# Layer 0 in token halves, and reciprocals by ScalarE's logarithm and exponential, in a four-layer recurrent mixer with experts

**Trace summary.** The page is one execution under the profiler, slowest core; times in us unless marked ns, Lnnn a source line. Parts: engine busy times, 40 slices in busy tenths (PEclk is TensorE's granted clock), DMA queues, the critical chain, the costliest instruction groups (busy, mean ns, idle before and its releaser), DMA issues. The chain is left out here.

```text
span 690.0 us, 9713 instructions
## 1 busy us (share of the span) xinstructions
PE 582.2 (84%) x2528; PEld 419.6 (61%) x2528; DVE 514.6 (75%) x1005; ACT 287.7 (42%) x586; POOL 289.4 (42%) x264
## 2 busy tenths in 40 slices
PE   0665699998799987889979997999999999889980
PEld 0445244466566665545546446899878779778960
DVE  5999599966799997659996512777766767667728
ACT  4125100144323334433333121677666667566710
POOL 2980032351354552325420575377333335336530
PEclk9775699979999999899998999899999999999995
DMA  8990011120101101011121393699999999999534
GB/s 289 341 342 8 0 32 30 32 72 21 46 24 46 37 10 47 0 32 46 30 70 68 127 291 116 190 313 299 302 288 288 287 292 295 277 280 282 164 127 178
DMA packets 63500, 103.84 MB, mean 150 GB/s; under 512 B 10309, under 2 KB 35722, under 8 KB 63320
## 3 DMA queue, kind: packets, MB, share of 16 engines
q1 hardware_dynamic: 45032, 82.24, 39.2%
q10 hardware_dynamic: 12512, 12.44, 6.6%
q0 software_dynamic: 5904, 8.56, 3.9%
HBM read 81.18 MB, written 29.74 MB: 161 GB/s over the span
## 5 line engine op out<-in xcount | busy, mean ns | idle before, releaser
L1090 POOL DMA_INDIRECT y_out<-scanbuf,arena x91 | 112.2, 1233 | 125.7 <-ACT scanbuf L965 102.1
L1508 DVE TENSOR_TENSOR w_lo<-arena,w_hi 128x704 fp32r<-128x704 f32 x91 | 81.3, 893 | 59.5 <-ACT w_hi L936 59.5
L936 ACT CAST w_hi<-arena 128x704 fp32r<-128x704 f32 x91 | 71.1, 781 | 33.3 <-DMA arena<-in_w 30.7
L674 PE MATMUL ps_acc<-w_hi,xg_hi 128*128 128x352 f32 x182 | 67.0, 368 | 11.3 <-DVE w_lo L1508 6.9
L1006 POOL TENSOR_TENSOR scanbuf<-scanbuf,now_n 128x256 f32<-128x256 f32 x24 | 24.4, 1018 | 98.1 <-DVE scanbuf L1171 98.1
L476 PE MATMUL ps_acc<-work,wring 128*128 128x512 f32 x128 | 59.8, 613 | 0.4 <-DMA wring<-in_we 0.4
L674 PE MATMUL ps_acc<-w_hi,xg_lo 128*128 128x352 f32 x182 | 59.2, 325 | 0.0
L674 PE MATMUL ps_acc<-w_lo,xg_hi 128*128 128x352 f32 x182 | 59.2, 325 | 0.0
L1189 DVE RECIPROCAL scanbuf<-scanbuf 128x256 f32<-128x256 f32 x32 | 56.0, 1751 | 0.8
L1160 DVE TENSOR_TENSOR_SCAN scanbuf<-decay,arena 128x256 f32<-128x256 f32 (+1 forms) x64 | 52.6, 863 | 0.3 <-issue 0.2
L1171 DVE TENSOR_TENSOR_SCAN scanbuf<-decay,scanbuf 128x256 f32<-128x256 f32 x64 | 47.5, 774 | 7.0 <-ACT scanbuf L749 7.0
(11 more groups left out here) (221 smaller groups left out, 1326.2 us busy)
## 6 DMA issues: line engine op xcount, KB each, us to landing
arena<-in_w SPq DMA_DIRECT2D x91, 352.0 KB
arena<-in_w SPq DMA_DIRECT2D x91, 160.0 KB
xs<-zrow SPq DMA_DIRECT2D x4, 3036.0 KB, 23.1
arena<-xs ACTq DMA_DIRECT2D x46, 264.0 KB, 8.2
wring<-in_w_l SPq DMA_DIRECT2D x11, 384.0 KB, 3.0
arena<-y_out SPq DMA_DIRECT2D x8, 512.0 KB, 6.5
wring<-in_w_l SPq DMA_DIRECT2D x10, 256.0 KB, 2.7
arena<-in_w_sh SPq DMA_DIRECT2D x1, 2304.0 KB, 8.5
```

Source lines behind the costliest of these rows:

```text
L674: last = mm(gu_bank[r % 2], x, w, start=(c == 0 and n == 0), stop=(c == KC - 1 and n == 2))
L936: nc.scalar.copy(w13_hi[:, r % 2, :], w13[r]).then_inc(wt_hi, 1)
L1090: nc.gpsimd.indirect_dma_start(y_out, bass.IndirectOffsetOnAxis(ap=xg[:, j % XRING, C:C + 1].bitcast(I32), axis=0), o3[:, j % ORING, :], N ...
L1508: v.tensor_tensor(w13_lo[:, r % 2, :], w13[r], w13_hi[:, r % 2, :].bitcast(F32), ALU.subtract).then_inc(wt_lo, 1)
```

**Starting point.**

| | before |
|---|---|
| median of 3 runs | 690.93 us |
| lowest to highest | 686.2 to 692.72 us |
| profiled execution: its own time | 691.82 us |
| profiled execution: span of the trace | 690.0 us |
| TensorE busy in the span | 582.2 us (84%) |
| VectorE busy | 514.6 us (75%) |
| ScalarE busy | 287.7 us (42%) |
| GpSimd busy | 289.4 us (42%) |

**Computes.**

```python
ek = exp(min(k, 30)); ekv = ek * v              # k and v are the same side input, in every layer
nf, df = scan forward  (a = a * decay + ekv,  b = b * decay + ek)
nb, db = scan backward (the same)
euk = exp(min(u + k, 30))
num = nf + nb - ekv + euk * v
den = df + db - ek + euk
y   = sigmoid(x) * num / max(den, 1e-8) * (0.8 + 0.2 * tf)
x   = x + experts(y)
# layer 0's experts: top 2 of 8 by a router, softmax over the two logits,
# out = sum over e of gate[e] * (y @ We[e] + be[e])
```

**Patch.**

- Layer 0's segments are taken in the order of the token halves (`ORDER`), its expert units too: all eight experts for the first 512 tokens, then all eight for the second. Each expert's weights are loaded once for each half. The first half is routed before the last segments are divided.
- The reciprocal of a segment in layers 0 and 1 becomes exp(-ln(den)) on ScalarE, and one Newton step on VectorE: a product, and a pass (den*s - 2)*s; the sign goes into `tfneg8`.
- The table set that holds both functions is loaded by explicit instructions. The sigmoids of layer 0 come before its scales, the gates of layer 0 are made from an exponential with a small reciprocal on VectorE.
- The split of the biases into three bf16 parts moves from VectorE to GpSimd.

```diff
+LOG_EXP_SET = 6
+ORDER = [cc * B + 2 * hh + b for hh in range(2) for cc in range(KC) for b in range(2)]
...
-        f0, f1, f2 = Ffn("f0", E), Ffn("f1", CH1), Ffn("f2", CH2)
+        f0, f1, f2 = Ffn("f0", E, [(e, h) for h in range(2) for e in range(E)]), Ffn("f1", CH1), Ffn("f2", CH2)
...
-            for j in range(E):
-                if j >= 2:
-                    sp.wait_ge(f0.h_used, f0.free(j - 2))
-                sp.dma_start(wring[:, j % 2, 0:KC * C], t["we"][j * P:(j + 1) * P, :]).then_inc(f0.w_in[j % 2], 16)
+            for q, (e, h) in enumerate(f0.order):
+                if q >= 2:
+                    sp.wait_ge(f0.h_used, q - 1)
+                sp.dma_start(wring[:, q % 2, 0:KC * C], t["we"][e * P:(e + 1) * P, :]).then_inc(f0.w_in[q % 2], 16)
...
+            for g in range(5):
+                add_terms(g)
+            pe.wait_ge(in_const, 16 * 11)
+            router(0, routers[:, 0], E, 0, logit_bank[0])
+            add_terms(5)
+            add_terms(6)
+            turn_gates(0, 0)
+            pe.wait_ge(gT_ready, 1)
+            spread(f0, 0, *f0.order[0])
+            add_bias(0, 0, 0, True)
+            for q in range(2 * E):
+                if q + 1 < 2 * E:
+                    spread(f0, q + 1, *f0.order[q + 1])
+                unit0(q)
+                if q == 0:
+                    add_terms(7)
+                elif q == 2:
+                    router(0, routers[:, 0], E, 1, logit_bank[1])
+                elif q == 4:
+                    turn_gates(0, 1)
+                elif q == 6:
+                    add_bias(0, 0, 1, True)
...
+            def seed_of(l, s):
+                g = SEGS * l + s
+                act.wait_ge(den_ready, g + 1)
+                fn(seed[:, s % 2, :], rden[:, s % 2, :], ACT.Ln).then_inc(seeded, 1)
+                act.wait_ge(seeded, 2 * g + 1)
+                fn(seed[:, s % 2, :], seed[:, s % 2, :], ACT.Exp, scale=-1.0).then_inc(seeded, 1)
...
+            for h in range(2):
+                input_sigmoid(0, h)
+            log_exp_tables("I-900002")
             act.wait_ge(gain_ready, 1)
             scale(0, 0, 0)
+            exp_euk(0)
             scale(0, 1, 1)
...
+            for s in range(6):
+                seed_of(0, s)
+                if s >= 3:
+                    exp_euk(s - 2)
+                scale(0, s + 2, s % 2)
+            gate_exp(1, 0)
             copy_gT(0, 0)
+            seed_of(0, 6)
+            seed_of(0, 7)
...
             for l in range(1, LAYERS):
                 exponent(l)
+            pool.wait_ge(bias_in, 16 * 6)
+            for n in range(3):
+                if n:
+                    own_wait(bias_step, 2 * n - 1)
+                    tt(biasr[:, :, :], (bias if n == 1 else biasr)[:, :, :], biasp[:, :, n - 1],
+                       ALU.subtract).then_inc(bias_step, 1)
+                    own_wait(bias_step, 2 * n)
+                ins = nc.gpsimd.tensor_copy(biasp[:, :, n], (biasr if n else bias)[:, :, :])
+                ins.then_inc(bias_step if n < 2 else bias_split, 1)
...
+            def below(l, s):
...
+                v.tensor_scalar(rden[:, s % 2, :], terms_of(l, s)[1], 1e-8, None, ALU.max).then_inc(den_ready, 1)
+            def divided(l, s):
...
+                v.tensor_tensor(rden[:, par, :], rden[:, par, :], seed[:, par, :], ALU.mult).then_inc(m_step, 1)
+                dve.wait_ge(m_step, QUOT * g + 1)
+                v.scalar_tensor_tensor(rden[:, par, :], rden[:, par, :], 2.0, seed[:, par, :],
+                                       ALU.subtract, ALU.mult).then_inc(m_step, 1)
+                dve.wait_ge(m_step, QUOT * g + 2)
+                v.scalar_tensor_tensor(seg(mix, ORDER[s]), terms_of(l, s)[0], tfneg8[:, ORDER[s]:ORDER[s] + 1],
+                                       rden[:, par, :], ALU.mult, ALU.mult).then_inc(m_step, 1)
...
+            forward(0, 0, 0)
+            for s in range(6):
+                if s == 0:
+                    backward(0, 0, 0)
+                    dve.wait_ge(ekv_ready, 1)
+                    forward(0, 1, 1)
+                    continue
+                sweep(0, s)
+                if s >= 2:
+                    divided(0, s - 2)
+                if s == 5:
+                    y_mult(0, 0)
+                below(0, s - 1)
+            sweep(0, 6)
+            divided(0, 4)
+            below(0, 5)
...
+            route_top2(0, 0, 2)
+            sweep(0, 7)
+            weigh0(0)
+            divided(0, 5)
+            below(0, 6)
+            weigh0(1)
+            divided(0, 6)
+            below(0, 7)
+            weigh0(2)
+            for l in range(1, LAYERS):
+                decays(l)
+            divided(0, 7)
+            y_mult(0, 1)
+            weigh0(3)
+            forward(1, 0, 0)
+            weigh0(4)
+            sweep(1, 0)
...
+            route_top2(0, 1, 4)
+            weigh0(5)
+            below(1, 0)
+            weigh0(6)
+            sweep(1, 1)
+            divided(1, 0)
...
+            weigh0(15)
+            below(1, 7)
             x_add(f0, 1)
+            divided(1, 7)
```

More of the change, by code:

```diff
@@ L24 @@
 LAYERS = 4
+LOG_EXP_SET = 6
+FWDS = 2
+BACKS = 2
 SEGS = KC * B
@@ L109, in build @@
         now_n = sb("now_n", [P, T])
+        seed = sb("seed", [P, 2, T])
+        tfneg8 = sb("tfneg8", [P, SEGS])
         routers = sb("routers", [P, 3, KC, E])
@@ L193, in build, with ps_mix @@
         out_bank = [ps_g, ps_u, ps_w, ps_m]
-        def ps_mix(s, par):
-            return ([ps_w, ps_m] if isinstance(s, int) and s >= SEGS - 2 else [ps_g, ps_u])[par]
+        def ps_mix(par):
+            return [ps_g, ps_u][par]
         ps_gates = [ps_w[:, :].bitcast(BF16), ps_m[:, :].bitcast(BF16)]
@@ L211, in build @@
         sum_step, m_step, gain_ready = sem("sum_step"), sem("m_step"), sem("gain_ready")
+        den_ready, seeded = sem("den_ready"), sem("seeded")
         x_upd, y_sig, y_ready = sem("x_upd"), sem("y_sig"), sem("y_ready")
@@ L215, in build @@
         dve_step = sem("dve_step")
-        bias_in, bias_split = sem("bias_in"), sem("bias_split")
+        bias_in, bias_split, bias_step = sem("bias_in"), sem("bias_split"), sem("bias_step")
         exp_in, exp_out = sem("exp_in"), sem("exp_out")
@@ L221, in build, with __init__ @@
         class Ffn:
-            def __init__(self, name, chunks):
+            def __init__(self, name, chunks, order=None):
                 self.n = chunks
-                self.order = unit_order(chunks)
+                self.order = order or unit_order(chunks)
                 self.at = {unit: q for q, unit in enumerate(self.order)}
@@ L440, in spread, with add_terms, unit0 @@
                 mm(ps_w[:, :], sel[:, row, :], gT[:, h * HALF:(h + 1) * HALF], start=True, stop=True).then_inc(f.w_done, 1)
-            def add_terms(g, par):
-                if not (isinstance(g, int) and not 2 <= g < SEGS - 2):
+            def add_terms(g):
+                if g >= 2:
                     pe.wait_ge(m_step, QUOT * (g - 1))
-                for side, now in enumerate((seg(eukv, g), seg(euk[:, 0], g))):
-                    pe.wait_ge(back_step, 2 * g + side + 1)
+                for side, now in enumerate((seg(eukv, ORDER[g]), seg(euk[:, 0], ORDER[g]))):
+                    pe.wait_ge(back_step, BACKS * g + (side + 1 if BACKS == 2 else 1))
                     if side == 0:
                         pe.wait_ge(sum_step, NOWS * g + NOWS)
-                    for n, term in enumerate((both[:, par, side, :], now)):
-                        last = mm(ps_mix(g, par)[:, side * T:(side + 1) * T], ident[:, :], term,
+                    for n, term in enumerate((both[:, g % 2, side, :], now)):
+                        last = mm(ps_mix(g % 2)[:, side * T:(side + 1) * T], ident[:, :], term,
                                   start=(n == 0), stop=(n == 1))
                 last.then_inc(sum0, 1)
[L455 to L472, removed]
+            def unit0(q):
+                e, h = f0.order[q]
+                pe.wait_ge(f0.w_in[q % 2], 16 * (q // 2) + 16)
                 pe.wait_ge(f0.h_ready, q + 1)
@@ L475, in _ @@
                     for k in range(KC):
-                        last = mm(quarter(ps_acc, c, h), wring[:, e % 2, k * C + c * P:k * C + (c + 1) * P],
+                        last = mm(quarter(ps_acc, c, h), wring[:, q % 2, k * C + c * P:k * C + (c + 1) * P],
                                   hid0[:, q % 2, k, :], start=False, stop=(k == KC - 1 and e == E - 1))
                 last.then_inc(f0.h_used, 1)
+            for g in range(5):
[20 more added lines that the diff above has]
+                    add_bias(0, 0, 1, True)
             def project(f, l, ps, off, q):
@@ L722, in _, with log_exp_tables @@
             fn = nc.scalar.activation
+            def log_exp_tables(name):
+                nc.scalar.add_instruction(mybir.InstLoadActFuncSet(
+                    act_func_set_id=LOG_EXP_SET, name=name, engine=mybir.EngineType.Activation))
             act.wait_ge(tf_sum, 1)
```

(132 more changed lines are left out.)

13 lines of the change are left out of this document (1 added, 12 removed).

**Effect.** The kernel now needs 1.2% more time.

The changed kernel takes 698.16 us (median of 4 runs, 695.3 to 698.71), the kernel before 690.34 us (4 runs): a ratio of 1.0115, with a 95% interval of 1.0072 to 1.0157. It is slower, where 679 us was forecast. The profiled execution took 697.92 us for a span of 696.1 us.

A forecast was written before the change was run, and what follows sets the result against it. VectorE was to bound until about 60 us, then run nearly level with TensorE under layer 0's units; first unit 16 to 18 us earlier, units grown to about 71 us, last sum 12 us earlier: 679 us, from 670 to 687.

The forecast's parts named there:

- Where VectorE bounds: VectorE bounds until about 60 us, then a routing stretch, then layer 0's sixteen expert units with VectorE and TensorE nearly level.
- Some 0.9 us saved in each of 16 segments, 14 us of VectorE.: Division: reciprocal of 1.75 us replaced by a product, about half of 0.71 us, and a pass of 0.48 us.
- The first unit at 59 to 61 us: Start of layer 0's expert units: 59 to 61 us instead of 77.05 us, 16 to 18 us earlier.
- the exponentials of layer 3 would hold the first gates: ScalarE's queue before the first unit: it must do layer 3's exponentials before serving layer 0's first gates; no separate size given.
- The units in about 71 us: Layer 0's sixteen units: VectorE about 68 us; TensorE 65.6 us plus router and slow clock, about 71 us; last sum near 131 us.
- The token halves: First half of tokens routed after about six segments instead of eight; by the rows the first weighting could follow near 53 us.
- The strongest way to slower: ScalarE, GpSimd, VectorE orders lock step; first unit at 70 us, units wait on seeds or weights: 692 us; slower by over 1%: 0.05.

**Why the prediction was wrong.**

The main cause of the loss is that the exchange of the reciprocal, which was to free 14 us of VectorE, freed almost none of its time and made it wait more. Up to the end of layer 0's experts VectorE was busy for 121.99 us, before for 123.62 us, and idle for 26.73 us, before for 19.05 us. In layer 1 the three passes of a division (a product, the Newton step, the product with the numerator) read two tiles each from SBUF, run beside GpSimd's additions of the present token's terms and take about double their time there; the reciprocal that they replace was not slowed. With these additions cut to 8 of 256 columns the changed kernel drew level with the kernel before (689.97 us, a ratio of 0.9997 with an interval of 0.9964 to 1.0029), so without the collisions the whole loss is gone, though not the forecast gain reached. The runs in order, by their traces (us):

| kernel | first weighting | last sum | VectorE busy up to it | idle |
|---|---|---|---|---|
| before | 75.40 | 142.67 | 123.62 | 19.05 |
| token halves alone, reciprocals kept | 61.94 | 145.31 | 123.90 | 21.41 |
| halves, exchange in layer 0 alone | 65.14 | 147.15 | 120.75 | 26.40 |
| the change: exchange in both layers | 65.84 | 148.72 | 121.99 | 26.73 |
| the change, layer 1's divisions one place later | 65.29 | 141.00 | 117.06 | 23.94 |
| the change, GpSimd's additions of layer 1 cut | 65.72 | 139.96 | 113.65 | 26.31 |

So the exchange in layer 0 freed 3.2 us of VectorE and cost 5.0 us of waiting; in layer 1 it freed nothing, and VectorE worked 1.2 us more. The kernel with the exchange in layer 0 alone took 696.32 us, the one without it 691.6 us, the change 698.16 us.

- *Where VectorE bounds.* The forecast had VectorE bind first and then run nearly level with TensorE under the units. Right in the main: VectorE's time set the units' pace, and more so than before. With the token halves the late units took one segment of layer 1 each, about 6 us on VectorE, while TensorE needs 3.6 us for a unit and 0.4 us to spread its gate; it waited for VectorE's weighting products up to 3.39 us. Two late units ran at a lower granted clock (4.97 us at 0.72 and 5.29 us at 0.68), but the unit behind each waited for VectorE even so.
- *"Some 0.9 us saved in each of 16 segments, 14 us of VectorE."* This step failed. I priced the new passes by rows taken where GpSimd stood still: half of a 0.71 us product, and 0.48 us. They do cost 0.42 + 0.42 + 0.48 us when nothing else runs. Beside GpSimd's additions in layer 1 they cost 0.88 + 0.83 + 0.83 us, more than the 1.75 + 0.48 us that they replaced. Up to the last sum: 28.0 us of reciprocals gone, 20.7 us of new passes, 2.3 us more for the last product (10.2 for 7.9 us), 4.5 us more for the scans (47.8 for 43.3 us), together 0.5 us less, and that with one division left for after the sum. Of the dearer scans 2.6 us are there with the halves alone (45.9 us).
- *Cross-checks of this step.* With GpSimd's additions cut to 8 columns the changed kernel took 689.97 us, 8 us less; the kernel before with the same cut 688.81 us, a ratio of 0.9981 with an interval that holds 1. GpSimd's work cost the new passes their gain and cost the old order nothing that could be measured; there TensorE ran the units without a gap, so time freed on VectorE could hardly have shown. With the additions left as they are and layer 1's divisions moved behind the next weighting product, the kernel took 691.69 us (a ratio of 1.0021, where the change has 1.0115). VectorE's passes account for 4.9 of the 7.7 us by which its last sum came earlier; the rest is a wait for the last unit that the moved division fills.
- *The first unit at 59 to 61 us.* It came at 68.58 us, and here a second step failed: the forecast gave the logarithms and exponentials in ScalarE's queue no time. They stood ahead of the scales, and VectorE waited 4.7 us for these (0.24 us in the kernel before in this stretch, 0.9 us with the halves alone). I had said that the exponentials of layer 3 would hold the first gates, and VectorE did wait 1.9 us there; with the reciprocals kept, these exponentials stood at the same place and held nothing, because no logarithm waited for VectorE ahead of them. It is the order of ScalarE's queue that counts and not that it is busy for 42% of the span. With the reciprocal back in both layers the first weighting came 3.9 us earlier, at 61.94 instead of 65.84 us. With the exponents taken off GpSimd as well as the additions it came only 1.9 us earlier, so for the start ScalarE's queue weighs more than GpSimd. No run changed the order of that queue alone.
- *The units in about 71 us.* They took 80.1 us (68.58 to 148.72 us). I had 68 us of VectorE's work; from the first weighting on it was 72.16 us in 82.88 us, and the rest were waits and gaps, among them 3.65 us for the last unit, behind which nothing was left to do.
- *The token halves.* They do bring the first weighting 13.5 us forward when they stand alone (61.94 for 75.40 us), but the last sum came at 145.31 instead of 142.67 us, and the kernel took 691.6 us, a ratio of 1.0046 (1.0006 to 1.0087): work that was done ahead of the units is now done under them, on the engine that bounds them. VectorE's total stayed the same, and the wait for the last unit grew from 0.74 to 3.65 us, which is about as much as the last sum came later. Starting earlier was worth nothing.
- *The strongest way to slower.* It named static orders that lock step, a first unit at 70 us, units that wait for a seed or a weight load, and 692 us. The first unit did slip, to 68.58 us, by ScalarE's order; but no unit waited long for a seed or a weight load, and the collision with GpSimd is not in it. That its 692 us lay nearer to the 698.16 us than the forecast was partly luck.

The Trainium skill, "SBUF — State Buffer", section "Who interferes with whom", says that a VectorE instruction with two SBUF inputs contends with a GpSimd instruction that reads SBUF, that one with a single SBUF input outside the two-port modes does not, and that the loser waits for the whole instruction. The trace of layer 1 agrees on who collides: each colliding pass ended 0.28 us after a GpSimd pass ended, and the weighting product with an input in PSUM kept its 1.2 us. The trace of layer 0 does not agree on the waiting: GpSimd's exponent passes read SBUF too and take about 4 us each, and yet three of four segments were divided in their midst at 0.39 to 0.43 us for each new pass.

What stays open: whether the exchange, freed of collisions, is worth anything over the reciprocal. The kernel with the divisions moved (1.0021, 0.9990 to 1.0052) and the one with the reciprocals in both layers (1.0046, 1.0006 to 1.0087) can't be told apart, and no run moved the collisions of layer 0 alone. The exchange without the token halves was not tried. Why GpSimd's additions slow VectorE's passes and its exponent passes mostly do not, no run shows.

**What to carry to other kernels.**

Before one slow VectorE instruction is split into several quick ones, look at what GpSimd does in that microsecond: price the new passes from rows that ran beside the same GpSimd work, and count how many inputs each reads from SBUF. Where they collide, moving them by one instruction, behind one that reads PSUM, can give back what the collision took. Where part of the work goes to another engine, look at what its queue then holds up behind a wait. And sum up the bounding engine's work over the whole stretch first: an order that starts a stage earlier gains nothing if that engine's total stays.

**What was not expected of the hardware.**

- A product of two SBUF tiles of 128x256 f32 took 0.40 to 0.42 us alone and 0.88 us beside GpSimd's addition of 0.95 us; the reciprocal of the same size took 1.72 to 1.75 us in either place.
- GpSimd's exponent passes of about 4 us each disturbed VectorE far less than its additions of 0.7 to 0.95 us. In the kernel before, eight of nine pairs of scans beside them kept 1.24 to 1.26 us and one took 2.15 us; in the changed kernel five of seven pairs there took 0.3 to 0.9 us more, and three of four segments were divided without loss. So a GpSimd pass did not always hold VectorE for its whole length.
